# Fewer TensorE events in a gather stage: neighbouring operations share one semaphore

### What does this kernel compute?

```python
pair_emb = jnp.concatenate([node_emb[src], node_emb[dst]], axis=-1)
h = jax.nn.relu(pair_emb @ W1 + b1)
interaction = h @ W2 + b2
gate = jax.nn.sigmoid(interaction @ Wg + bg)
gated = interaction * gate
summed = jax.ops.segment_sum(gated, src, num_segments=N)
counts = jax.ops.segment_sum(jnp.ones((src.shape[0],)), src, num_segments=N)
pooled = summed / jnp.maximum(counts, 1.0)[:, None]
x = _layernorm(x + pooled)
...
```

### Which lines change?

The semaphores of `spread` and `source_part` become one, raised at the end of the source part. Those of `combine` and `turn` become one, raised at the end of the turn. `interact` raises its semaphore once, at the last of its four matmuls. The waits on ScalarE and VectorE are renumbered to fit; the matmuls and their order stay.

```diff
@@ -1058,11 +1058,11 @@
             to_src = [sb(c, f"to_src{b}", [P, GRP, P]) for b in range(2)]
             s_v = [sem(f"e0_sorted{r}") for r in range(RING)]
             s_g = [pool_dma_sem(f"e0_gathered{r}") for r in range(RING)]
-            (s_io, s_ini, s_vs, s_vt, s_idx, s_s, s_fs, s_a, s_h, s_t, s_re, s_i, s_sig, s_msg, s_c, s_acc) = (
+            (s_io, s_ini, s_vs, s_vt, s_idx, s_sa, s_fs, s_h, s_ct, s_re, s_i, s_sig, s_msg, s_acc) = (
                 sem(f"e0_{n}") for n in (
-                    "iota", "started", "values_summed", "values_turned", "indices_made", "sources_spread", "from_sources",
-                    "source_part", "added", "turned", "relu_done", "interaction", "gate_done", "messages",
-                    "combined", "accumulated"))
+                    "iota", "started", "values_summed", "values_turned", "indices_made", "spread_and_source_part",
+                    "from_sources", "added", "combined_and_turned", "relu_done", "interaction", "gate_done", "messages",
+                    "accumulated"))
             values_v = [sorted_d[a][0:NTI * P // GS, :].rearrange("(t x) f -> t (x f)", x=P // GS) for a in range(RING)]
             spread_ps, part_ps, turn_ps = bank[0], bank[1], bank[2]
             inter_ps, comb_ps, value_ps = [bank[3], bank[4]], [bank[5], bank[6]], bank[7][:, P:P + TS]
@@ -1149,7 +1149,7 @@
                         t = g * GRP + u
                         last = pe.matmul(spread_ps[:, u * P:(u + 1) * P], lhsT=rows_b[:, t:t + 1].to_broadcast([TS, P]),
                                          rhs=locb[r][:, :], start=True, stop=True)
-                    last.then_inc(s_s, 1)
+                    return last
 
                 def source_part(j, g, ks):
                     hold(pe, s_fs, j * NG + (g + 1))
@@ -1159,7 +1159,7 @@
                         last = pe.matmul(part_ps[:, u * D:(u + 1) * D], lhsT=from_src[g % 2][:, u * P:(u + 1) * P],
                                          rhs=edge_sums[:, bass.ds(ks[u], 1), 0:D].rearrange("p k f -> p (k f)"),
                                          start=True, stop=True)
-                    last.then_inc(s_a, 1)
+                    return last
 
                 def turn(j, g):
                     hold(pe, s_h, j * NG + (g + 1))
@@ -1168,7 +1168,7 @@
                     for h in range(GRP // 2):
                         last = pe.transpose(turn_ps[:, h * P:(h + 1) * P],
                                             H[g % 2][:, 2 * h:2 * h + 2, :].rearrange("p t f -> p (t f)"), ident[:, :])
-                    last.then_inc(s_t, 1)
+                    return last
 
                 def interact(j, g):
                     hold(pe, s_re, j * NG + (g + 1))
@@ -1179,9 +1179,10 @@
                                   rhs=bias_ig[:, 0:GRP // 2, :].rearrange("p t f -> p (t f)"), start=True, stop=False)
                     for u in range(GRP):
                         half = slice(u % 2 * D, u % 2 * D + D)
-                        pe.matmul(inter_ps[u % 2][:, u // 2 * P:(u // 2 + 1) * P],
-                                  lhsT=HT[g % 2][half, u // 2 * P:(u // 2 + 1) * P], rhs=w_ig[half, :],
-                                  start=False, stop=(u >= GRP - 2)).then_inc(s_i, 1)
+                        last = pe.matmul(inter_ps[u % 2][:, u // 2 * P:(u // 2 + 1) * P],
+                                         lhsT=HT[g % 2][half, u // 2 * P:(u // 2 + 1) * P], rhs=w_ig[half, :],
+                                         start=False, stop=(u >= GRP - 2))
+                    last.then_inc(s_i, 1)
 
                 def combine(j, g):
                     hold(pe, s_msg, j * (2 * NG) + 2 * (g + 1))
@@ -1190,14 +1191,14 @@
                     for u in range(GRP):
                         last = pe.matmul(comb_ps[g % 2][0:D + 1, u * P:(u + 1) * P], lhsT=msg[g % 2][:, u, :],
                                          rhs=to_src[g % 2][:, u, :], start=True, stop=True)
-                    last.then_inc(s_c, 1)
+                    return last
 
                 turn_values(0, 0)
                 turn_values(1, 1)
-                spread(0, 0, 0)
+                spread(0, 0, 0).then_inc(s_sa, 1)
                 source_part(0, 0, blocks_of("pe", 0, 0, 1))
-                spread(0, 0, 1)
-                turn(0, 0)
+                spread(0, 0, 1).then_inc(s_sa, 1)
+                turn(0, 0).then_inc(s_ct, 1)
 
                 def body(j, r, n):
                     for g in range(NG):
@@ -1209,7 +1210,7 @@
                         if not past_end(j, g, 2):
                             spread(j2, r2, g2)
                         if not past_end(j, g, 1):
-                            source_part(j1, g1, ks[g % 2 * GRP:(g % 2 + 1) * GRP])
+                            source_part(j1, g1, ks[g % 2 * GRP:(g % 2 + 1) * GRP]).then_inc(s_sa, 1)
                         if g == 2 and not (isinstance(j, int) and j + 2 >= NCS):
                             turn_values(j + 2, (r + 2) % RING)
                         interact(j, g)
@@ -1218,18 +1219,18 @@
                         elif since(j, 1):
                             combine(j - 1, NG - 1)
                         if not past_end(j, g, 1):
-                            turn(j1, g1)
+                            turn(j1, g1).then_inc(s_ct, 1)
                 tile_loop(pe, body)
-                combine(NCS - 1, NG - 1)
+                combine(NCS - 1, NG - 1).then_inc(s_ct, 1)
 
             @block.scalar
             def _(act):
                 act.wait_ge(s_ini, 1)
 
                 def relu(j, g):
-                    act.wait_ge(s_t, j * NG + (g + 1))
+                    act.wait_ge(s_ct, j * NG + (g + 1))
                     if g >= 2 or since(j, 1):
-                        act.wait_ge(s_i, j * (GRP * NG) + GRP * (g - 1))
+                        act.wait_ge(s_i, j * NG + (g - 1))
                     act.activation(HT[g % 2][:, :], turn_ps[:, 0:GRP // 2 * P], ACT.Relu).then_inc(s_re, 1)
 
                 relu(0, 0)
@@ -1237,7 +1238,7 @@
                 def body(j, r, n):
                     for g in range(NG):
                         j1, r1, n1, g1 = ahead(j, r, n, g, 1)
-                        act.wait_ge(s_i, j * (GRP * NG) + GRP * (g + 1))
+                        act.wait_ge(s_i, j * NG + (g + 1))
                         if g >= 2 or since(j, 1):
                             act.wait_ge(s_msg, j * (2 * NG) + 2 * (g - 1))
                         act.activation(gate[g % 2][:, :, :, :], inter[:, :, :, D:2 * D], ACT.Sigmoid).then_inc(s_sig, 1)
@@ -1269,23 +1270,23 @@
                     split(dve, idx[r][:, :], loc[r][:, :], value_ps, step).then_inc(s_idx, 1)
 
                 def from_sources(j, g):
-                    dve.wait_ge(s_s, j * NG + (g + 1))
+                    dve.wait_ge(s_sa, j * NG + (g + 1))
                     dve.tensor_scalar(from_src[g % 2][:, :], spread_ps[:, :], next_p[:, 0:1], None,
                                       ALU.is_equal).then_inc(s_fs, 1)
 
                 def add(j, r, n, g):
                     if g == 0:
                         dve.wait_ge(s_g[r], n * (16 * TS) + 16 * TS)
-                    dve.wait_ge(s_a, j * NG + (g + 1))
+                    dve.wait_ge(s_sa, j * NG + (g + 2))
                     if g >= 2 or since(j, 1):
-                        dve.wait_ge(s_t, j * NG + (g - 1))
+                        dve.wait_ge(s_ct, j * NG + (g - 1))
                     psA = part_ps[:, 0:GRP * D].rearrange("p (t f) -> p t f", t=GRP)
                     dve.tensor_tensor(H[g % 2][:, :, :], psA, G[r][:, g * GRP:(g + 1) * GRP, :], ALU.add)\
                         .then_inc(s_h, 1)
 
                 def to_sources(j, r, g):
                     if g >= 2 or since(j, 1):
-                        dve.wait_ge(s_c, j * NG + (g - 1))
+                        dve.wait_ge(s_ct, j * NG + (g + 1))
                     dve.wait_ge(s_idx, j + 1)
                     dve.tensor_tensor(to_src[g % 2][:, :, :], bc(one_ps, 1, [P, GRP, P]),
                                       bc(loc[r][:, g * GRP:(g + 1) * GRP], 2, [P, GRP, P]), ALU.is_equal)\
@@ -1299,7 +1300,7 @@
 
                 def accumulate(j, g, u, ks):
                     if u == 0:
-                        dve.wait_ge(s_c, j * NG + (g + 1))
+                        dve.wait_ge(s_ct, j * NG + (g + (2 if past_end(j, g, 1) else 3)))
                     if g or u or since(j, 1):
                         dve.wait_ge(s_acc, j * (GRP * NG) + (g * GRP + u))
                     sums = sums_t[:, bass.ds(ks[u], 1), :].rearrange("p k f -> p (k f)")
```

### What does the profiler show before the change?

How to read it: one execution, slowest core, us unless ns; L and a number is a source line. 1 busy time by engine, 2 the same in 40 slices (tenths; PEclk the granted TensorE clock), 3 DMA queues, 4 the chain that set the end, 5 groups by cost and what they waited for, 6 DMA issues and landing times. The chain is left out here.

```text
span 28792.9 us, 166537 instructions
## 1 busy us (share of the span) xinstructions
PE 5991.9 (21%) x34814; PEld 4340.7 (15%) x34865; DVE 10370.4 (36%) x16063; ACT 4081.7 (14%) x4905; POOL 17981.5 (62%) x17388
## 2 busy tenths in 40 slices
PE   3665555555555000000000000000000024000000
PEld 1434444444444000000000000000000012000000
DVE  5873333333333555555322222232222233122223
ACT  0000000000000222222111111111111122111111
POOL 3454444444443777777677777767777744777775
PEclk7556656666666555555555555555555567555555
DMA  3410000000001333333122222212222235111111
GB/s 118 144 24 16 15 15 16 15 15 16 16 15 14 96 95 96 94 96 94 49 49 48 49 49 48 45 42 48 49 49 48 49 128 213 48 49 48 49 48 36
DMA packets 902365, 1622.28 MB, mean 56 GB/s; under 512 B 476228, under 2 KB 532424, under 8 KB 877228
## 3 DMA queue, kind: packets, MB, share of 16 engines
q0 software_dynamic: 588016, 661.44, 12.8%
q10 hardware_dynamic: 88081, 530.69, 4.6%
q1 hardware_dynamic: 225957, 427.27, 4.4%
HBM read 815.65 MB, written 802.54 MB: 56 GB/s over the span
## 5 line engine op out<-in xcount | busy, mean ns | idle before, releaser
L1123 POOL DMA_INDIRECT G<-tabB_d,idx x3240 | 3083.9, 952 | 4202.2 <-DVE loc L572 3255.7
L1497 POOL DMA_INDIRECT c2e_G<-tabH_d,c2e_idx x3125 | 3325.8, 1064 | 1048.0 <-issue 1029.4
L1497 POOL DMA_INDIRECT c1e_G<-tabH_d,c1e_idx x3125 | 3312.8, 1060 | 1060.7 <-issue 1042.5
L1497 POOL DMA_INDIRECT e_G<-y_d,e_idx x3125 | 3286.1, 1052 | 1100.1 <-issue 1062.4
L1497 POOL DMA_INDIRECT e_G<-tabG_d,e_idx x3125 | 3279.3, 1049 | 1088.0 <-issue 1074.5
L1640 PE MATMUL psum<-ident,fin_c 128*128 128x128 f32 x4 | 1.5, 486 | 8821.9 <-issue 8821.9
L1640 PE MATMUL psum<-ident,fin 128*128 128x128 f32 x4 | 1.5, 486 | 8789.6 <-issue 4412.0
L1640 PEld LDWEIGHTS psum<-ident,fin_c 128*128 128x128 f32 x4 | 1.0, 310 | 8822.2 <-issue 8822.2
L1640 PEld LDWEIGHTS psum<-ident,fin 128*128 128x128 f32 x4 | 1.0, 310 | 8790.3 <-issue 8790.3
L1191 PE MATMUL psum<-to_src,msg 128*65 128x128 f32 x6480 | 1257.8, 356 | 0.2 <-DVE sums_t L1306 0.2
L1587 DVE COPY e_wd<-e_contc 128x25 f32<-128x25 f32 x125 | 24.5, 196 | 3390.3 <-DMA e_G<-y_d,e_idx 3390.3
(11 more groups left out here) (519 smaller groups left out, 19692.0 us busy)
## 6 DMA issues: line engine op xcount, KB each, us to landing
state_d<-e_rows ACTq DMA_DIRECT2D x250, 825.0 KB
y_d<-yb SPq DMA_DIRECT2D x98, 2048.0 KB
state_d<-c1e_rows ACTq DMA_DIRECT2D x125, 825.0 KB
state_d<-c2e_rows ACTq DMA_DIRECT2D x125, 825.0 KB
firstrows_d<-zeros ACTq DMA_DIRECT2D x80, 1250.0 KB
e_Br<-firstrows_d SPq DMA_DIRECT2D x125, 800.0 KB
G<-tabB_d,idx POOLq DMA_INDIRECT x3240
e_G<-tabG_d,e_idx POOLq DMA_INDIRECT x3125
```

The source lines that it names most:

```text
L1123: pool.indirect_dma_start(out=G[r][:, t, :], out_offset=None, in_=tabB_d, in_offset=bass.IndirectOffsetOnAxis(ap=idx[r][:, t:t + 1], axis= ...
L1497: pool.indirect_dma_start(out=G[r][:, t, :], out_offset=None, in_=table, in_offset=bass.IndirectOffsetOnAxis(ap=idx[r][:, t:t + 1], axis=0))\
```

### How long did it take before?

| | |
|---|---|
| measured, median of 3 | 28812.41 us |
| profiled execution's own time | 28794.61 us |
| its span | 28792.9 us |
| GpSimd busy | 17981.5 us (62%) |
| VectorE busy | 10370.4 us (36%) |
| TensorE matmul busy | 5991.9 us (21%) |
| ScalarE busy | 4081.7 us (14%) |
| gathers of the stage, line 1123 | 3240, mean 952 ns |

### What did the forecast say?

The gather stage was taken as bound by slow delivery of TensorE's events during gathers, not by arithmetic or GpSimd alone. Saving 8 us a tile over 135 tiles, 1.08 ms, gave 27,730 us, range 26,900 to 28,600 us.

### What happened to the run time?

The kernel now needs 1.6% more time.

The changed kernel takes 29248.17 us (median of 8 runs) against 28804.59 us of the kernel before beside it: a ratio of 1.0158, with a 95% interval of 1.0147 to 1.0169. The profiled span goes from 28792.9 to 29277.1 us, 484 us more.

The account below looks back on a forecast made before the run.

Parts of the forecast that it names:

- TensorE's events being delivered slowly: First layer's gather stage, while gathers run: each TensorE event takes about 4.6 us, read from the gate's 18.3 us for four.
- 3.3 groups: Groups of a tile forecast to advance during its gathers, for about two before; saves 8 us a tile, 1.08 ms over 135.
- events are held until the gathers end whatever their number: Gather stage: strongest way to a slower kernel, leaving only the later comparison's cost, 29,130 us; chance of slower 0.07.
- the later comparison: VectorE's comparison also waits for the source part's matmuls; mostly hidden by free slots, otherwise some 0.4 us over 810 groups.
- The stage adds in full to the kernel: Later layers are untouched and run after the gather stage, so its saving of 1.08 ms reaches the end in full.

### Why was the prediction wrong?

**Forecast and outcome.** Faster was forecast, 27,730 us. The kernel became slower, 29248.17 us for 28804.59 (ratio 1.0158, 1.0147 to 1.0169).

**The main cause.** In this stage the edges are walked in 135 tiles, each tile in six groups, and GpSimd fetches a tile's rows with 24 gathers. For each group TensorE does a spread, a source part and a turn among others; VectorE compares the spread's result and adds the gathered rows to the source part's. One semaphore for spread and source part releases VectorE's comparison only at the end of the source part, and the add, which stands behind the comparison in VectorE's queue, comes late: 1.16 us after the source part's end for 0.11 us (medians at the high clock). TensorE's turn waits for the add, and the next spread stands behind the turn. At the high one of its two clock levels (2.4 GHz, the low one is 1.2 GHz) TensorE then idles (median 0.52 us a group for 0.00), and it is at the high clock in 19% of the groups for 58%, without those that the gathers hold up. A tile takes 58.1 us for 54.4 us; 3.7 us x 135 tiles = 500 us, beside 484 us between the two profiled spans. That the late add is the cause is shown by three runs: that merge alone, ratio 1.0100; the change with that merge alone taken out, 28817.07 us, ratio 1.0009; the whole change with the add put ahead of the comparison in VectorE's queue, 28842.36 us, ratio 1.0013.

**The failed step: "TensorE's events being delivered slowly", about 4.6 us each.** The prediction divided an 18.3 us wait of the gate, ScalarE's sigmoid on the interaction, by the interaction's four events, and took it that three events a group let 3.3 groups pass during a tile's gathers instead of two, to save 8 us a tile. The waits are real, but the number of events does not set them. With 17 events a group instead of 8 the kernel before took 28803.11 us (ratio 0.9993), and two groups passed during the gathers still. With the interaction's four events made one, the gate still waited 21.5 us on average for what the trace calls remote, a releaser that it does not identify. In the changed kernel one event took 21.6 us, from the interaction's end in the trace to the gate, and exactly two combines, TensorE's sum of a group's messages, started during the gathers in all 110 tiles counted. So nothing was saved during the gathers, 29.8 us a tile in both kernels.

The rows on hand spoke against the division: in the same tile ScalarE's relu and VectorE's comparison and add, each released by a single event, started 2.1 us and 7.8 us apart (6265.83, 6267.97 and 6275.77 us). Nor did the price fit the count that it was read from: eight events at 4.6 us are 36.8 us, so that not one group would pass in 30 us, and two did. And of the 3.3 groups only 30/13.8 = 2.2 came from the price; the rest had no row behind it.

The prediction named an alternative, that events are held until the gathers end whatever their number. That is nearer to the traces: ScalarE's longest wait of a tile ended after the tile's last gather in all 118 tiles counted before (4.36 us after its end, median) and in 105 of 110 with the change (4.35 us). It is not the whole of it, as single results do come through during the gathers, and the longest wait ended after the last gather in only 88 of 117 tiles with 17 events a group and in 47 of 116 with the add ahead of the comparison.

What holds these results back stays open. The Trainium skill (Perfetto Trace Analysis, Per-engine timelines, Tensor Engine Instruction) says that the profiler estimates the end of a matmul, and that the semaphore goes out only after PSUM has acknowledged the bytes. By that, the matmuls themselves may finish late instead of their events; no run here tells the two apart.

**The second failed step: the later comparison, "which free slots on VectorE should mostly hide".** It was named as the way to a slower kernel, at 0.4 us over 810 groups, 29,130 us. The direction of that alternative was right. That the merge of spread and source part alone took 29129.03 us is chance, since the lateness has no single size: at the low clock it is hidden (6.45 and 6.48 us a group), at the high clock a group takes 4.37 us for 3.76 us, and the larger part is indirect, by the clock. Tiles with the same number of high-clock combines take the same time in both kernels to within 1 us; before, 32 of 118 tiles had none or one, after, 84 of 110.

**What held.** The stage adds in full to the kernel: 3.9 us a tile more of GpSimd's wait for indices (28.4 for 24.5 us) answers to the loss. The arithmetic did not change.

**How firm the link from idle to clock is.** In all nine kernels profiled the two go together. The six in which the add is not held up behind a late comparison, the one with the add ahead among them, have a median idle of 0.00 us and 48% to 63% of groups at the high clock; the three in which it is have 0.50 to 0.52 us and 19% to 24%. The add-ahead run changed only VectorE's order and brought the clock back. It also shows that the sum of the idle is not what counts: its mean idle in a high-clock group, 0.66 us, is that of the changed kernel (0.61 us), but it lies at the gathers; between them it is 0.08 us for 0.38 us.

Within one kernel, too, idle goes before the fall. Take the stretches at the high clock that began 31 to 45 us after a tile's first gather: they fell back before the next tile's gathers or held until then. Before, 33 of 78 fell; TensorE idled 0.37 us a group in the first two whole groups of those, and 0.11 us in the 45 that held. With the change 21 of 23 fell (0.40 us), with the merge of spread and source part alone 35 of 35 (0.42 us), with the add ahead 17 of 54 (0.23 us, and 0.10 us in those that held). No run held the clock fixed with the idle left in.

The Trainium skill (TensorE: Matmul & The Clock Gate, Part 1) says that the clock gate goes by how busy the engine has been, and in its section on a second failure mode of the gate tells of a kernel in which "the PE micro-idles between MM groups frequently enough that HAM oscillates" (PE is TensorE, HAM the monitor that sets the gate). This trace agrees: all stretches at the high clock lasted 11.7 us on average before (127) and 6.5 us after (83).

Open is why the high clock is also reached less often from the low one: stretches of the kind above began 78 times in 118 tiles before and 23 times in 110 after, though a group at the low clock has 0.05 us of idle on average in both kernels.

### What carries over to other kernels?

Before two events are merged, look who waits for the earlier one and what stands behind that waiter in its in-order queue: the cost here came not from the comparison but from the add behind it, and turning these two took nearly all of it away (1.0013). Count events as a cost only where a run with more of them is slower; nine more a group cost nothing here. Here half a microsecond of idle a group cost more by the clock than by itself: compare group lengths at each clock level before a loss is put down to latency, and look where the idle lies, not only at its sum.

### What did the runs show of the hardware that was not expected?

- Nine more semaphore events a group on TensorE, over 810 groups, did not change the time (0.9993, 0.9978 to 1.0007).
- While a tile's 24 indirect gathers are started, TensorE's results reach the other engines late: from the interaction's end in the trace to the gate 26.5 us with 8 events a group, 21.6 us with 3 and 22.9 us with 17, in one tile each. In every tile counted in all nine kernels exactly two combines started during the gathers.
- From the end of the add to the spread in a high-clock group with register loads took at least 1.33 us in all nine kernels, 0.59 us of it the load itself; only where TensorE still had work did this stay hidden.
- In the kernel before, the 33 high-clock stretches between the gathers that fell back had 0.37 us of TensorE idle a group in their first two groups, the 45 that held 0.11 us.
- One event for the interaction in place of four gave 0.9943 (0.9922 to 0.9965) alone, and nothing beside the merge of combine and turn (1.0009); this is not explained.
